# Delta stage: first chunk's sums of squares on ScalarE, gate, score and output products in other slots

## The edit

The sums of squares of the output (`ostat`) of the first chunk of each unit come from the accumulator of ScalarE's Square, one instruction for each head, and VectorE's two reductions stay for the second chunk alone. The power on GpSimd (`of`) goes from the start of slot 14 of its chunk to the end of slot 13. One k-q product of each chunk goes one slot later. Gate products go from (2, 2, 5) to (2, 5, 6) for the first chunk and (2, 5, 12) for the second; the output's transposes of the second chunk from (21, 22, 25) to (19, 20, 23), and its output projection from 27 to 25. The small `q_eps` goes from slot 3 to 6.

```diff
-    KK_AT, KQ_AT = ((6, 7), (9, 10)), ((13, 14), (17, 18))
+    KK_AT, KQ_AT = ((6, 7), (9, 10)), ((13, 14), (18, 19))
-    GATE_AT, OT_AT, Y_AT = (2, 2, 5), (21, 22, 25), 27
+    GATE_AT, OT_AT, Y_AT = ((2, 5, 6), (2, 5, 12)), ((21, 22, 25), (19, 20, 23)), (27, 25)
...
         @block.gpsimd
-                C = chunk(t, 14)
-                if C is not None:
-                    ostat_step.need(pool, C)
-                    o_normed.need(pool, C - 1)
-                    pool.tensor_tensor(of[:], ostat[:, 1, :], minus_half[:, 0:H], ALU.pow).then_inc(of_sb.sem, 1)
                 for i in range(2):
                     C = chunk(t, 14 + i)
...
+                C = chunk(t, 13)
+                if C is not None:
+                    ostat_sb.need(pool, C)
+                    o_normed.need(pool, C - 1)
+                    pool.tensor_tensor(of[:], ostat[:, 1, :], minus_half[:, 0:H], ALU.pow).then_inc(of_sb.sem, 1)
...
         @block.scalar
                     mine = slice(HB * i, HB * i + HB)
-                    act.activation(vr[:, C % 3, mine], o[:, C % 2, mine], ACT.Square).then_inc(osq_sb.sem, 1)
+                    if C % 2 == 0:
+                        of_sb.need(act, C - 1)
+                        for h in heads(i):
+                            e = act.activation(vr[:, C % 3, h, :], o[:, 0, h, :], ACT.Square, accum_out=ostat[:, 0, h:h + 1])
+                    else:
+                        e = act.activation(vr[:, C % 3, mine], o[:, 1, mine], ACT.Square)
+                    e.then_inc(osq_sb.sem, 1)
...
         @block.vector
-                C = chunk(t, 3)
+                C = chunk(t, 6)
                 if C is not None:
                     q_summed.need(dve, C)
-                    ostat_step.need(dve, C - 2)
+                    ostat_sb.need(dve, C - 2)
...
                 for i in range(2):
-                    C = chunk(t, 11 + i)
+                    C = chunk_of(t, 11 + i, 1)
                     if C is not None:
                         osq_sb.need(dve, C, i + 1)
                         mine = slice(HB * i, HB * i + HB)
-                        dve.tensor_reduce(ostat[:, 0, mine], vr[:, C % 3, mine], AX.X, ALU.add).then_inc(ostat_step.sem, 1)
+                        dve.tensor_reduce(ostat[:, 0, mine], vr[:, C % 3, mine], AX.X, ALU.add).then_inc(osum_sb.sem, 1)
```

More of the change, by code:

```diff
@@ L953, in delta_attention @@
     osq_sb = mark("osq_sb", 2)
-    ostat_step = mark("ostat_step", 3)
+    osum_sb = mark("osum_sb", 2)
+    ostat_sb = mark("ostat_sb")
     of_sb = mark("of_sb")
@@ L981, in chunk, with chunk_of @@
         return C if rest == 0 and 0 <= C < CHUNKS else None
+    def chunk_of(t, at, cc):
+        C = chunk(t, at)
+        return C if C is not None and C % 2 == cc else None
     def tile_of(t):
@@ L988, in delta_attention @@
     SOLVE_AT = 16
-    KK_AT, KQ_AT = ((6, 7), (9, 10)), ((13, 14), (17, 18))
+    KK_AT, KQ_AT = ((6, 7), (9, 10)), ((13, 14), (18, 19))
     INVERT_AT = dict(x4=23, y4=25, x5=28, y5=30, x6=32, y6=34)
-    GATE_AT, OT_AT, Y_AT = (2, 2, 5), (21, 22, 25), 27
+    GATE_AT, OT_AT, Y_AT = ((2, 5, 6), (2, 5, 12)), ((21, 22, 25), (19, 20, 23)), (27, 25)
     def misc_uses(t):
-        for k, when in enumerate(GATE_AT):
-            C = chunk(t, when)
-            if C is not None:
-                yield "gate", C, k
-        for k, when in enumerate(OT_AT):
-            C = chunk(t, when)
-            if C is not None:
[L1002 to L1005, removed]
+        for cc in range(2):
+            for k, when in enumerate(GATE_AT[cc]):
+                C = chunk_of(t, when, cc)
+                if C is not None:
+                    yield "gate", C, k
+        for cc in range(2):
+            for k, when in enumerate(OT_AT[cc]):
+                C = chunk_of(t, when, cc)
+                if C is not None:
+                    yield "ot", C, k
+        for cc in range(2):
+            C = chunk_of(t, Y_AT[cc], cc)
+            if C is not None:
+                yield "y", C
         for i in range(2):
@@ L1102, in _ @@
             for t in range(LAST):
-                n = unit(t, 31)
+                n = unit(t, START + GATE_AT[1][2] - HALF + 1)
                 if n is not None and n + 2 < UNITS:
@@ L1149, in _ @@
                                     .then_inc(u16_in.sem, 16)
[L1150 to L1154, removed]
+                for cc in range(2):
+                    C = chunk_of(t, Y_AT[cc] + 1, cc)
+                    if C is not None:
+                        copied(sp, ("y", C))
+                        row = C // PER * ROWS + PAD + C % PER * P
+                        sp.dma_start(dst[row:row + P, :], out[:, cc]).then_inc(stored[cc].sem, 16)
             for i in range(2):
@@ L1297, in misc @@
             def misc(t):
-                for k, when in enumerate(GATE_AT):
-                    C = chunk(t, when)
-                    if C is not None:
[L1301 to L1322, removed]
+                for cc in range(2):
+                    for k, when in enumerate(GATE_AT[cc]):
+                        C = chunk_of(t, when, cc)
+                        if C is not None:
+                            bank = claim(pe, ("gate", C, k))
+                            mm = pe.matmul(ps[:, bank, :], ht[:, C // 2 % 3, 3 + cc * P:3 + (cc + 1) * P], wg[:, k * 512:(k + 1) * 512],
+                                           start=True, stop=True)
+                            filled(mm, ("gate", C, k))
@@ new lines, in misc @@
+                for cc in range(2):
+                    for k, when in enumerate(OT_AT[cc]):
+                        C = chunk_of(t, when, cc)
+                        if C is not None:
+                            o_normed.need(pe, C)
+                            bank = claim(pe, ("ot", C, k))
+                            for i in range(4):
+                                m = 4 * k + i
+                                mm = pe.transpose(ps[:, bank, i * P:(i + 1) * P],
+                                                  o[:, cc].rearrange("p h v -> p (h v)")[:, m * P:(m + 1) * P], ident[:])
+                            filled(mm, ("ot", C, k))
@@ L1323, in misc @@
+                for cc in range(2):
+                    C = chunk_of(t, Y_AT[cc], cc)
+                    if C is not None:
+                        copied(pe, ("ot", C, 2))
+                        bank = claim(pe, ("y", C))
+                        for m in range(NV):
+                            mm = pe.matmul(ps[:, bank, 0:D], ot[:, m, :], wo[:, m, :], start=m == 0, stop=m == NV - 1)
+                        filled(mm, ("y", C))
                 for i in range(2):
@@ L1483, in misc @@
             def misc(t):
[L1484 to L1496, removed]
+                for cc in range(2):
+                    for k, when in enumerate(GATE_AT[cc]):
+                        C = chunk_of(t, when, cc)
+                        if C is not None:
+                            o_gated.need(act, C - 1)
+                            bank = take(act, ("gate", C, k))
+                            emptied(act.activation(gate[:, k * 512:(k + 1) * 512], ps[:, bank, :], ACT.Silu), ("gate", C, k))
+                for cc in range(2):
+                    for k, when in enumerate(OT_AT[cc]):
+                        C = chunk_of(t, when, cc)
+                        if C is not None:
+                            take(act, ("y", C - 1))
+                            bank = take(act, ("ot", C, k))
+                            emptied(act.activation(ot[:, 4 * k:4 * k + 4, :], ps[:, bank, :].rearrange("p (m i) -> p m i", i=P), ACT.Copy),
+                                    ("ot", C, k))
                 for m in range(4):
@@ L1502, in misc @@
                             bvr_sb.need(act, n)
-                            ostat_step.need(act, C - 3, 2)
+                            if (C - 3) % 2 == 0:
+                                osq_sb.need(act, C - 3)
+                            else:
+                                osum_sb.need(act, (C - 3) // 2)
                             bank = take(act, ("vt", n, cc, m))
@@ L1605, in output_norm @@
                     of_sb.need(dve, C - 1)
-                    ostat_step.need(dve, C, 2)
+                    if C % 2 == 0:
+                        osq_sb.need(dve, C)
+                    else:
+                        osum_sb.need(dve, C // 2)
                     q_eps_sb.need(dve, C)
                     dve.scalar_tensor_tensor(out=ostat[:, 1, :], in0=ostat[:, 0, :], scalar=1.0 / DV, in1=q_eps[:, C % 2],
-                                             op0=ALU.mult, op1=ALU.add).then_inc(ostat_step.sem, 1)
+                                             op0=ALU.mult, op1=ALU.add).then_inc(ostat_sb.sem, 1)
             def taps(t):
@@ L1629, in misc @@
             def misc(t):
[L1630 to L1635, removed]
+                for cc in range(2):
+                    C = chunk_of(t, Y_AT[cc], cc)
+                    if C is not None:
```

(4 more changed lines are left out.)

## The computation

```python
q = _silu_conv(h @ Wq); k = _silu_conv(h @ Wk); v = _silu_conv(h @ Wv)   # causal taps of 4
q = _l2norm(q) * scale; k = _l2norm(k)
def step(S, inp):                    # one token after another
    S = S * jnp.exp(g_t)[..., None, None]
    delta = (v_t - jnp.einsum('bhk,bhkv->bhv', k_t, S)) * b_t[..., None]
    S = S + jnp.einsum('bhk,bhv->bhkv', k_t, delta)
    return S, jnp.einsum('bhk,bhkv->bhv', q_t, S)
o = _rmsnorm(o, onorm_w) * jax.nn.silu(h @ Wg)      # mean of squares over the 192 of a head
x = x + o.reshape(B, T, H * dv) @ Wo
```

## Where the time went without the edit

| | |
|---|---|
| time, median of 3 runs | 3762.31 us (3756.7 to 3772.59) |
| the profiled execution | 3786.4 us, span 3784.6 us |
| PE, PEld busy | 3303.1 us (87%), 2481.1 us (66%) |
| DVE, ACT, POOL busy | 2725.0 us (72%), 2038.9 us (54%), 1798.9 us (48%) |

### Its profile

How to read it: one execution, slowest core, us unless ns; L and a number is a source line. 1 busy time by engine, 2 the same in 40 slices (tenths; PEclk the granted TensorE clock), 3 DMA queues, 4 the chain that set the end, 5 groups by cost and what they waited for, 6 DMA issues and landing times. The chain is left out here.

```text
span 3784.6 us, 87201 instructions
## 1 busy us (share of the span) xinstructions
PE 3303.1 (87%) x32714; PEld 2481.1 (66%) x32714; DVE 2725.0 (72%) x5753; ACT 2038.9 (54%) x4599; POOL 1798.9 (48%) x1631
## 2 busy tenths in 40 slices
PE   4789999999999999968999999986898699899998
PEld 3577777787777777845666566654666366656665
DVE  5677777777778777557777677775999477767775
ACT  3555666566666556514666366632444366636662
POOL 3355555555555555334665266632121466526662
PEclk8789999999999999989999999997999799999999
DMA  4111111111111111032122321231212222131122
GB/s 124 24 24 25 27 25 27 25 25 25 25 25 25 25 25 24 11 105 71 46 54 52 94 49 46 71 82 49 49 47 55 63 53 65 45 90 44 47 71 70
DMA packets 409630, 182.71 MB, mean 48 GB/s; under 512 B 235808, under 2 KB 384384, under 8 KB 406656
## 3 DMA queue, kind: packets, MB, share of 16 engines
q1 hardware_dynamic: 409216, 177.15, 19.1%
HBM read 94.47 MB, written 40.12 MB: 36 GB/s over the span
## 5 line engine op out<-in xcount | busy, mean ns | idle before, releaser
L1197 POOL TENSOR_TENSOR delta_cv<-delta_cv,delta_last_tap 96x256 f32<-96x256 f32 (+1 forms) x384 | 332.8, 867 | 667.8 <-DVE delta_cv L1626 667.8
L1933 POOL TENSOR_TENSOR g_a_rn<-g_a_clip,g_minus_half 128x16 f32<-128x16 f32 x64 | 186.4, 2912 | 270.9 <-DVE g_a_clip L2197 242.7
L1933 POOL TENSOR_TENSOR f_a_rn<-f_a_clip,f_minus_half 128x16 f32<-128x16 f32 x64 | 186.3, 2912 | 260.5 <-DVE f_a_clip L2197 232.2
L2150 ACT ACTIVATE g_a_pr<-g_ps,g_a_nb,g_a_rn 128x128 f32<-128x128 f32 x512 | 185.9, 468 | 146.4 <-DVE g_a_nb L2231 146.4
L2150 ACT ACTIVATE f_a_pr<-f_ps,f_a_nb,f_a_rn 128x128 f32<-128x128 f32 x512 | 185.9, 468 | 146.3 <-DVE f_a_nb L2231 146.3
L1461 ACT ACTIVATE delta_cv<-delta_ps,delta_conv_qk 96x256 f32<-96x256 f32 x256 | 121.2, 473 | 237.1 <-PE delta_ps L1294 236.2
L1618 DVE SCALAR_TENSOR_TENSOR delta_cv<-delta_ps,delta_conv_qk,delta_cv 96x256 f32<-96x256 f32 x256 | 122.1, 477 | 161.3 <-ACT delta_last_tap L1463 161.0
L1238 PE MATMUL delta_ps<-delta_state,delta_qk 96*128 96x192 f32 x1024 | 198.4, 338 | 17.2 <-issue 12.7
L1618 DVE SCALAR_TENSOR_TENSOR delta_cv<-delta_ps,delta_conv_v,delta_cv 128x256 f32<-128x256 f32 x192 | 92.0, 479 | 152.1 <-ACT delta_last_tap L1463 150.5
L1238 PEld LDWEIGHTS delta_ps<-delta_state,delta_qk 96*128 96x128 f32 x1024 | 168.0, 193 | 31.0 <-issue 27.5
L1461 ACT ACTIVATE delta_cv<-delta_ps,delta_conv_v 128x256 f32<-128x256 f32 x192 | 91.0, 474 | 172.0 <-PE delta_ps L1294 171.9
(11 more groups left out here) (350 smaller groups left out, 10472.1 us busy)
## 6 DMA issues: line engine op xcount, KB each, us to landing
f_a_vm<-f_a_v SPq DMA_DIRECT2D x128, 130.0 KB, 2.3
g_a_vm<-g_a_v SPq DMA_DIRECT2D x128, 130.0 KB, 2.3
delta_gd<-delta_dram_row SPq DMA_DIRECT2D x16, 1024.0 KB, 4.7
window_vm<-window_v SPq DMA_DIRECT2D x64, 128.0 KB, 2.3
f_m_x<-y SPq DMA_DIRECT2D x24, 256.0 KB, 3.5
delta_dram_inv<-delta_sub SPq DMA_DIRECT2D x16, 256.0 KB, 2.1
f_m_more<-x SPq DMA_DIRECT2D x16, 256.0 KB, 3.9
x<-f_m_x SPq DMA_DIRECT2D x16, 256.0 KB, 2.3
```

The source lines that it names most:

```text
L1197: pool.tensor_tensor(cv[0:M, t % 3], cv[0:M, t % 3], last_tap[0:M, t % 3], ALU.add).then_inc(summed.sem, 1)
L1933: pool.tensor_tensor(rn[:, u % 2], clip[:, u % 2], minus_half[:], ALU.pow).then_inc(rn_sb.sem, 1)
L2150: e = act.activation(pr[:, u % 2, half, i, :], ps[:, score_bank(u, half), i * P:(i + 1) * P], ACT.Exp, bias=nb[:, u % 2, half, i:i + 1], s ...
```

## Forecast, written ahead of the run

Bound: VectorE nearly full from 761 to 778 us, then GpSimd full to 791, TensorE stopping 2.45 us per unit. 2.0 less 0.5 is 1.5 us per unit, 24 us in 16; with less slow-clock time 3736 us, range 3705 to 3765.

## Measured

The edit hardly moved the run time (-0.31%).

The changed kernel took 3758.01 us (median of 20 runs), the kernel before 3768.68 us (20 runs beside them): the ratio is 0.9969, with a 95% interval of 0.9959 to 0.9980. It is faster by 0.3%, about 11 us; 3736 us had been forecast.

What follows compares the result with a forecast made beforehand.

Steps and rivals of the forecast that it cites:

- the middle case of the three: Whole kernel: time within 0.5% of the kernel before, chance 0.30; faster by over 0.5% had 0.60, slower 0.10.
- VectorE's full stretch ends 1.7 to 2 us sooner: 761 to 778 us: two reductions of 0.94 us leave VectorE, output projection goes earlier; slot 20 comes 1.7 to 2 us sooner.
- The gated products on GpSimd, and with them the gate wait, end about 2 us sooner: Behind GpSimd's diagonal solve: the 1.65 us power fills the hole there, so gated products and gate wait end about 2 us earlier.
- ScalarE's eight accumulating squares cost nothing that counts: Eight accumulating squares replace two on ScalarE, busy for only 7.16 of 17 us; they were given no price.
- The moved gate products lose 0.5 us a unit: Second gate product, hidden before the stop, is done later; third goes into busy slot 4; 0.5 us lost per unit.
- The 2.0 us won: Per unit: the gain side of the sum, 2.0 us, before 0.5 us is taken off for the gate products.
- Somewhat less slow-clock time after the shorter waits: TensorE's clock after the waits: somewhat less time at the slow clock, added to the 24 us without its own figure.
- The way to 3775 us: Strongest opposite case: slot 4's gate costs about 2 us, TensorE waits longer for the gate; units grow 0.8 us; no own chance.

## Afterwards

### Why the prediction was right in its direction and wrong in its size

The forecast was 3736 us, 24 to 26 us less; 11 us less came (ratio 0.9969), within the range of 3705 to 3765 us and in the middle case of the three, within 0.5%, which had been given 0.30. The sum had been 2.0 us won per unit less 0.5 us lost. Point by point (a slot is one of the 28 steps of a unit; per unit, means of twelve units of one execution):

- *VectorE's full stretch ends 1.7 to 2 us sooner.* Right: slots 14 to 20 went from 21.94 to 19.72 us, and from 21.49 in units without a low clock there. Alone this is worth nothing that can be measured: with only the sums moved to ScalarE, and every slot as before, the kernel took 3766.4 us, ratio 0.9990 (0.9969 to 1.0012), because TensorE then waits for the gate as before.
- *The gated products on GpSimd, and with them the gate wait, end about 2 us sooner, because the power goes into a hole behind the diagonal solve.* Right in size when counted from the end of the solve: the second gated product ends 6.5 us behind it instead of 8.4, and x4, the first product of the block inversion, starts 7.4 us behind it instead of 9.7. It is the same time as that won in slots 14 to 20: from the start of slot 21 to x4 it is 7.6 us as before. The hole was there, 1.5 to 2.5 us in each unit before. But the place of the power is not what fills it in most units: with only the sums moved and the power in its old place GpSimd ran on without a gap in seven of twelve units, and with all else changed, the gate products in their old slots and the power back, in eight of twelve. What mainly closes the hole is that VectorE is early.
- *ScalarE's eight accumulating squares cost nothing that counts.* Not contradicted, but no run isolates it: four of them with the reads of the accumulator take 1.4 us instead of 0.84, and ScalarE is busy for 11.2 of the 19.7 us of slots 14 to 20.
- *The moved gate products lose 0.5 us a unit.* This is the step that failed. They lose about 2.4. With the second chunk's second gate product alone put back into slot 22 the kernel took 3719.0 us, ratio 0.9869 (0.9837 to 0.9901): 39 us less than the changed kernel (38 by the ratios), more than three times what the change brought. The product had been nearly free, since TensorE ran it while it would otherwise have waited for GpSimd. Without it TensorE idles twice, 2.1 and 1.5 to 2 us, right ahead of x4; then x4 and the dense work behind it run at a low clock in every unit: a granted 0.53 over 7 us, eight products in 2.93 us instead of 1.57, and 9.18 us from x4 to slot 25 where it is 6.41 with the product back. This is the main cause of the measured outcome. Leaving out the low clock in slots 2 to 5, the change wins 2.3 us up to x4, loses 1.1 us in slots 0 to 6 and 0.9 us behind x4 (9.18 us to slot 25 against 8.25 before), so that hardly anything is left; with the second product in its old slot the 0.9 us lost become 1.8 us won, and slot 25 is rid of a gate product.
- *The 2.0 us won.* Too small as well: with the second chunk's gate products left in their old slots the rest of the change took 3729.1 us, ratio 0.9872 (0.9846 to 0.9897), 41 to 48 us or 2.6 to 3.0 us a unit. Part of it is that x4 is then followed by 6.41 us in every unit, which the forecast did not have. So two misses partly cancel.
- *Somewhat less slow-clock time after the shorter waits.* Right in the sum, wrong in the place: the traces show 6.3 us at the lower level per unit instead of 10.8, but the waits ahead of x4 became two, and the low clock came at x4 and behind it in all of twelve units, against nine before. In slots 2 to 5, where it fell in four of twelve units before, at 4.4 us each, it no longer falls. That is 1.5 of the 1.9 us by which the profiled units differ; the profiled execution of before was 18 us above its median, so what share it has of the 11 us is not shown. Why it falls there in some units and not in others, the runs do not settle.
- *The way to 3775 us: TensorE comes earlier and only waits longer, and the gate product in slot 4 costs 2 us.* Its first half came about. The product in slot 4 costs 1.1 us (26.0 instead of 24.9 us in slots 0 to 6), yet with the second product back the kernel is as fast with the third in slot 4 as in slot 25 (ratios 0.9869 and 0.9872).

The Trainium skill, "Perfetto Trace Analysis", section "Matmul Optimizations", says that the matmul engine scales its power with its utilization and that matmuls should therefore run back to back in batches. The traces agree in the main: in the changed kernel TensorE was busy for 4.34 of 8 us ahead of x4 and then had a clock of 0.53; with the second gate product back it was busy for 6.21 of 8 us ahead of x4 and then had 1.00. They do not agree in every unit: in one unit of the kernel before TensorE was busy for 5.36 of 8 us ahead of x4, stopped for 2.5 us, and had 1.00 behind it.

### What to carry to other kernels

Here a product that TensorE ran while it had to wait was nearly free, and it was lost twice when it moved: it costs its time in the new place, and the idle time that it left was followed by TensorE's low clock over the next dense stretch. Before products are moved out of a slot, look at what ends the wait around them: if it is not the engine that the change relieves, leave them there. And a relief is worth what the next wait lets through (two reductions less on VectorE, alone, gave a ratio of 0.9990); try it alone before slots are moved around it.

### What the runs showed of the hardware that had not been expected

- The place of a stop counts for what the low clock costs. Over twelve units of each of the eight kernels (the two and six variants of them), 68 units had a stop of 2.0 us or more that ended at most 2.6 us ahead of x4: in 63 of them the low clock fell at x4 or behind it, and x4 to slot 25 took 8.0 to 9.6 us. In the other five, and in all 28 units without such a stop, it took 6.41 us. In one such unit of the changed kernel the clock was 0.53 over the 7 us from x4 on. With the gate products in their old slots the stop of 2.0 us ended 4.8 us ahead of x4; the clock was 0.66 over the 5 us ahead of x4 and 1.00 behind it.
- A small VectorE instruction beside a GpSimd instruction took up to ten times its time. In the changed kernel 31 of the 32 `q_eps` (128x8) took 0.16 or 0.17 us, with no GpSimd instruction running when they started. In the kernel before most of the first chunks' took 1.74 us and the others 0.3 to 1.3 us, and each of the 32 ended 0.03 us behind the end of a GpSimd instruction that had run beside it: one from 746.20 to 747.94 us, while GpSimd multiplied `o` from 746.45 to 747.92. Slots 7 to 13, which hold the longer ones, became 0.17 us shorter (19.56 to 19.39), with other products moved in the same slots. Why the two are tied, no run shows.
- A square with accumulator is two instructions on ScalarE. Of the changed kernel:

```profile
564.39 0.36 ACT L1461 ACTIVATE delta_vr<-delta_o 128x192 f32<-128x192 f32 x1
564.65 0.20 ACT L1461 ACTIVATION_READ_ACCUMULATOR delta_vr<-delta_o 128x1 f32 x1
564.74 0.36 ACT L1461 ACTIVATE delta_vr<-delta_o 128x192 f32<-128x192 f32 x1
```

The read takes 0.20 us, of which 0.10 lie under the square; a pair comes every 0.35 us.
- The store of the solved blocks (256 KB) took 2.7 us (median) in the changed kernel, where it was issued 2.8 us behind a load of 1 MB, and 5.5 us with six of the fourteen steps of GpSimd's solve left out, where it was issued 0.4 us behind that load.
